# Edge heads: half of batch 0's loads moved behind the block's start, the coarse scales' loads cut in six pieces

### What does this kernel compute?

```python
# layer "scale" (three scales of the image: 1, 1/2, 1/4 of its side)
for i, scale in enumerate((1, 2, 4)):
    xs = avg_pool(x, scale)
    q, k, v = split(pointwise(depthwise3x3(xs)));  q, k = q + pos(xs), k + pos(xs)
    attn = softmax(einsum('bhdn,bhdm->bhnm', q, k) / 16 ** 0.5)
    outputs.append(resize(einsum('bhnm,bhdm->bhdn', attn, v)))
out = fusion_w @ concatenate(outputs) + fusion_b

# layer "edge" (1024 tokens of each of the 4 images)
scores = einsum('bihd,bjhd->bhij', q, k) / 4 + col_bias     # a bias per head and key
out = einsum('bhij,bjhd->bihd', softmax(scores), v) @ Wo + bo
```

### What was edited?

`HeadsFirst.load` takes a half s. The scales' input block calls it for both halves, as before. The edge layer's input block calls it for half 0 alone (with the bias rows); half 1 is loaded at the head of SP's list in heads3. The wait for `cleared` (POOL's filling of the rows of ones) stays in front of the bias load, and a second one stands before the loop over g. `HeadsEarly.load` takes a part i and j (0: q and v, 1: k), and heads0 issues one such piece behind `load_v` of each of the groups 1 to 6.

```diff
@@ HeadsFirst
-    def load(self, sp):
-        for s in range(2):
-            self.load_qk(sp, 0, s, self.qk_loaded[s])
-            if s == 0:
-                sp.wait_ge(self.cleared, 2)
-                if self.bias_parts is not None:
-                    sp.dma_start(self.ks[STACK:STACK + 3, :], self.bias_parts.rearrange("l h n -> l (h n)")).then_inc(self.biased, 16)
-            self.load_v(sp, 0, s)
+    def load(self, sp, s):
+
+        self.load_qk(sp, 0, s, self.qk_loaded[s])
+        if s == 0 and self.bias_parts is not None:
+            sp.wait_ge(self.cleared, 2)
+            sp.dma_start(self.ks[STACK:STACK + 3, :], self.bias_parts.rearrange("l h n -> l (h n)")).then_inc(self.biased, 16)
+        self.load_v(sp, 0, s)
@@ HeadsEarly
-    def load(self, sp):
+    def load(self, sp, i, j):
+
         n, LB = self.n, self.LB
-        for i in range(B // LB):
-            part = slice(i * LB * n, (i + 1) * LB * n)
-            for parts, dram, slots in ((self.qs, self.scratch.q, Q_PART), (self.ks, self.scratch.k, K_PART)):
-                for slot, level in enumerate(slots):
+        part = slice(i * LB * n, (i + 1) * LB * n)
+        parts, dram, slots = ((self.qs, self.scratch.q, Q_PART), (self.ks, self.scratch.k, K_PART))[j]
+        for slot, level in enumerate(slots):
...
+        if j == 0:
             sp.dma_start(self.vs[:, i * LB:(i + 1) * LB], self.scratch.v[i * LB:(i + 1) * LB].rearrange("b p t c -> p b t c")).then_inc(self.v_loaded[i], 16)
@@ many_heads_attention, SP
             else:
+                if first.bias_parts is not None:
+                    first.load(sp, 1)
+                sp.wait_ge(cleared, 2)
+                pieces = [(one, i, j) for one in later for i in range(B // one.LB) for j in range(2)]
                 for g in range(2 * B):
...
-                    if 1 <= g <= len(later):
-                        later[g - 1].load(sp)
+                    if 1 <= g <= len(pieces):
+                        one, i, j = pieces[g - 1]
+                        one.load(sp, i, j)
@@ conv_head_inputs, SP
-                    first.load(sp)
+                    for s in range(2):
+                        first.load(sp, s)
@@ head_inputs, SP
                 if b == 2:
-                    first.load(sp)
+                    first.load(sp, 0)
```

More of the change, by code:

```diff
@@ L636, in __init__ @@
         self.v_loaded = [m.nc.alloc_semaphore(f"{name}_v_loaded{i}") for i in range(B // self.LB)]
-    def load(self, sp):
+    def load(self, sp, i, j):
         n, LB = self.n, self.LB
-        for i in range(B // LB):
-            part = slice(i * LB * n, (i + 1) * LB * n)
-            for parts, dram, slots in ((self.qs, self.scratch.q, Q_PART), (self.ks, self.scratch.k, K_PART)):
-                for slot, level in enumerate(slots):
-                    to = parts[slot * HD:(slot + 1) * HD, :].rearrange("r (g n) -> r g n", g=8)[:, :, part]
-                    sp.dma_start(to, dram[level].rearrange("(g r) b n -> r g (b n)", r=HD)[:, :, part]).then_inc(self.qk_loaded[i], 16)
+        part = slice(i * LB * n, (i + 1) * LB * n)
+        parts, dram, slots = ((self.qs, self.scratch.q, Q_PART), (self.ks, self.scratch.k, K_PART))[j]
+        for slot, level in enumerate(slots):
+            to = parts[slot * HD:(slot + 1) * HD, :].rearrange("r (g n) -> r g n", g=8)[:, :, part]
+            sp.dma_start(to, dram[level].rearrange("(g r) b n -> r g (b n)", r=HD)[:, :, part]).then_inc(self.qk_loaded[i], 16)
+        if j == 0:
             sp.dma_start(self.vs[:, i * LB:(i + 1) * LB], self.scratch.v[i * LB:(i + 1) * LB].rearrange("b p t c -> p b t c")).then_inc(self.v_loaded[i], 16)
```

### What does the profiler show before the change?

One profiled execution on the slowest core, in us unless ns is written; L12 is line 12 of the kernel. 1 busy time (PEld: TensorE's weight loads), 2 busy tenths in 40 slices (PEclk: granted clock), 3 DMA queues, 4 the chain that ended last, 5 costly groups with the idle time before them and its releaser, 6 DMA issues. The chain is left out here.

```text
span 2144.1 us, 29779 instructions
## 1 busy us (share of the span) xinstructions
PE 1690.9 (79%) x9116; PEld 861.6 (40%) x9116; DVE 1399.3 (65%) x2755; ACT 988.8 (46%) x1816; POOL 257.6 (12%) x272
## 2 busy tenths in 40 slices
PE   4998697997999965758776199633799999975798
PEld 3776342222232222335555088512122232225476
DVE  4752698886888857356665134365788888845566
ACT  2554232565677742014533066423167776762243
POOL 1010201000000000000221545410001100100000
PEclk9999897898999977779987599857599999996799
DMA  2270174084234100103000131219123222200000
GB/s 81 103 121 1 36 149 167 1 122 78 51 62 65 25 11 1 29 27 98 17 16 13 43 109 56 66 49 217 59 31 65 58 50 51 50 14 1 20 0 39
DMA packets 114817, 120.85 MB, mean 56 GB/s; under 512 B 22980, under 2 KB 88972, under 8 KB 113692
## 3 DMA queue, kind: packets, MB, share of 16 engines
q1 hardware_dynamic: 101118, 102.07, 21.4%
q0 software_dynamic: 13600, 17.58, 2.8%
HBM read 77.38 MB, written 41.75 MB: 56 GB/s over the span
## 5 line engine op out<-in xcount | busy, mean ns | idle before, releaser
L953 DVE TENSOR_REDUCE heads_mx<-heads_n_bank 128x1 f32<-128x1024 f32 (+2 forms) x536 | 625.3, 1206 | 148.1 <-PE heads_n_bank L836 144.5
L934 ACT ACTIVATE heads_prob<-heads_t_bank 128x512 f32<-128x512 f32 (+1 forms) x1064 | 549.6, 601 | 365.1 <-PE heads_t_bank L855 364.8
L836 PE MATMUL heads_n_bank<-scale_ks,scale_qs 96*128 96x512 bf16 (+2 forms) x608 | 182.4, 395 | 41.1 <-PEq L43 24.7
L836 PE MATMUL heads_n_bank<-edge_ks,edge_qs 99*128 99x512 bf16 x512 | 164.2, 405 | 52.3 <-PEq L43 41.0
L855 PE MATMUL heads_t_bank<-scale_qs,scale_ks 99*128 99x512 bf16 (+2 forms) x608 | 173.1, 373 | 18.4 <-DMA scale_qs<-heads_mrows 14.9
L869 PE MATMUL heads_o_bank<-heads_prob,scale_vs 128*32 128x512 f32 (+2 forms) x1216 | 152.5, 576 | 13.0 <-DVE scale_out L971 11.7
L855 PE MATMUL heads_t_bank<-edge_qs,edge_ks 102*128 102x512 bf16 x512 | 155.3, 382 | 3.8 <-ACT heads_prob L934 3.8
L869 PE MATMUL heads_o_bank<-heads_prob,edge_vs 128*32 128x512 f32 x1024 | 136.4, 605 | 0.1
L836 PEld LDWEIGHTS heads_n_bank<-scale_ks,scale_qs 96*128 96x128 bf16 (+1 forms) x608 | 49.0, 105 | 185.8 <-issue 102.7
L836 PEld LDWEIGHTS heads_n_bank<-edge_ks,edge_qs 99*128 99x128 bf16 x512 | 39.5, 99 | 187.5 <-issue 117.1
L855 PEld LDWEIGHTS heads_t_bank<-scale_qs,scale_ks 99*128 99x128 bf16 (+1 forms) x608 | 58.5, 103 | 121.4 <-ACT heads_prob L934 55.9
(11 more groups left out here) (331 smaller groups left out, 2555.8 us busy)
## 6 DMA issues: line engine op xcount, KB each, us to landing
edges_text<-edges_targets SPq DMA_DIRECT2D x16, 512.0 KB, 3.7
scale_qs<-scale_q_parts SPq DMA_DIRECT2D x60, 128.0 KB, 5.1
scale_ks<-scale_k_parts SPq DMA_DIRECT2D x60, 128.0 KB, 7.2
heads_wide<-heads_inverse_d POOLq DMA_DIRECT2D x14, 512.0 KB, 8.5
edge_qs<-edge_q_parts SPq DMA_DIRECT2D x48, 128.0 KB, 4.3
edge_ks<-edge_k_parts SPq DMA_DIRECT2D x48, 128.0 KB, 6.4
routed_x<-attn_zeros SPq DMA_DIRECT2D x2, 2600.0 KB
experts_xs<-routed_x SPq DMA_DIRECT2D x16, 325.0 KB
```

What stands on the lines that cost most here:

```text
L836: last = pe.matmul(ps[0:TN, at_:at_ + CH], query(b, slice(0, KB), s, h, j, t * TN, TN), key(b, slice(0, KB), s, j, i * CH, CH), start=True ...
L934: act.activation(to[:], t_ps[score_bank(of, place, g)[0]][0:TN, 0:HP * CH], ACT.Exp, scale=scale).then_inc(exped, 1)
L953: dve.tensor_reduce(mx[:, u % UC:u % UC + G], scores, AX.X, ALU.max, negate=True).then_inc(first_used, 1)
```

### What were the times without the change?

| what | us |
|---|---|
| median of 3 runs | 2147.29 (2143.82 to 2149.95) |
| the profiled execution | 2145.99 |
| its span, first to last instruction | 2144.1 |
| PE busy in the span | 1690.9 (79%) |
| DVE busy | 1399.3 (65%) |
| ACT busy | 988.8 (46%) |
| POOL busy | 257.6 (12%) |

### What was expected?

DMA waits were taken to bound two places, the edge input block's end and scale 0's second batch: -13.8 - 16.7 + 3.4 = -27.1 us, giving 2118.9 on the profiled execution and 2120.2 us against the median, range 2112 to 2129.

### Did it help?

The kernel now needs 1.1% less time.

The changed kernel took 2127.01 us (median of 4 runs, 2123.01 to 2127.82) beside 2145.64 for the kernel before (4 runs, 2143.82 to 2149.95): 18.6 us less. The ratio is 0.9887, 95% interval 0.9867 to 0.9908; the quotient of the two medians, 0.9913, lies just above it. Timed again on another chip it was 0.9896 (0.9881 to 0.9911), 22.0 us by the medians. The forecast was 2120.2 us, its range 2112 to 2129.

What follows compares the result with a forecast made beforehand.

Steps and rivals of the forecast that it cites:

- the two places: End of the edge attention's input block and scale 0's attention, where the diff moves DMAs; savings of 13.8 and 16.7 us.
- the sum: Whole kernel: -13.8 for the edge block, -16.7 for the stall, +3.4 for collisions, together -27.1 us.
- the stall: Scale 0's attention, second batch's first group: TensorE waits for row DMAs queued behind 26 loads; 16.7 us, all to go.
- the collisions: Scale 0: DVE's cast held until POOL's multiplication ends; two expected for one before, 3.4 us each, net +3.4.
- signs of being wrong: Waits for edge_qs or edge_ks at slot 16, late row DMAs, or first edge matmul after 1500 less scale 0's saving.
- Edge input block: Edge attention's input block: loading only half 0 before batch 2's stores saves 13.8 us, capped at 19.8.
- The moved half: Head of the edge attention block: half 1's 13 DMAs land before the first row transfers and cost nothing.
- grazing: Scale 0, 0.75 MiB pieces: POOL's multiplication at +17.7 to +20.0 barely reaches the cast at +19.75; not counted as collision.
- four collisions: Rival, scale 0: 0.75 MiB pieces collide too; three or four collisions, 2123.6 or 2127.0 us; chance 0.20.
- The lock: Scale 0: VectorE and GpSimd share an exclusive port pair, held for a whole instruction, so the cast ends with POOL's multiplication.
- Slower: Rival, scale 0: each of six pieces holds the next row DMAs, at 7 us apiece about 2159 us; chance 0.02.
- the edge saving missing: Rival, edge input block: slowed stores or instruction fetches shrink the 13.8 to a few us, about 2132; chance 0.05.

Runs made afterwards that it cites:

- e6: The changed kernel with SP issuing each piece only after POOL's heads_wide of that group has landed; median 2115.42 us, ratio 0.9853 to the kernel before.
- e12: The changed kernel run a third time, unaltered, beside the kernel before on another chip; its profiled execution took 2121.08 us.

### Why was the prediction right?

- **Direction and range**: right. The result lies 7 us above the forecast and inside its range. By the table the two places gave 28.0 us in the mean where the sum says 27.1, but that closeness is in part luck: as the points below show, the stall and the collisions were both set too small, and the two errors have opposite signs. In the profiled pair the stages between took 8.1 us more (663.57 and 671.66); the forecast took them to be constant because it read one profile. They also brought one of the prediction's own signs of being wrong: the first edge matmul came at 1493.36, later than 1500 less the 15.0 that scale 0 saved. Counted from the first edge store the block was right, 48.3 us where the forecast's 1498.1 gives 47.0.
- **Edge input block, 13.8 us**: 12.5 in the first pair, 13.4 in the mean of the table. The half's transfers set the end, as worked out from the landing of the stores. Batch 2's stores landed 23.2 us after the first load where "some 22" was said.
- **The moved half, nothing**: right. No wait for it in the attention block, where TensorE's longest is 1.1 us, for DVE; its 13 DMAs were issued between 1493.17 and 1500.75, 16 us before the first rows.
- **The stall, 16.7 us**: gone, as said, and the groups run at 23.4 (23.75 across a batch's end) apart from the casts. Its size was read from a profile where it was at its smallest; the mean of the four is 19.4.
- **Collisions, two for one, +3.4**: this step failed in its count and in its price, and the errors cancel in the pair of profiles. It interpolated POOL's wait by the MiB beside it and gave 13.6 us for 0.75 MiB; measured were 14.20 and 14.47, close to the 14.86 and 15.20 of 1.25 MiB, so all four pieces of scale 1 collide. Its own +17.7 to +20.0 already reached past the cast's start at +19.75; it set this grazing at nothing. Scale 2's pieces gave 12.36 and 12.14, as said. The price, fixed at 3.4 each though the loss lasts as long as the overlap does, took the cast of the one collision seen, 1.89, and the clock that fell behind it; measured were casts of 0.88 to 1.90 and no fall in that profile, and each interval lost its cast's length less 0.17. The four cost 4.8 us there, the forecast's two 6.8. The "four collisions" rival had the count right, at 13.6 for the four where the five profiles gave 4.3 to 10.4, 6.5 in the mean. And the collision of the kernel before was at its dearest in the profile read, 3.4 us: in the three other profiles that cast took 0.64 to 0.90 and the two intervals lost 0.5 to 0.8. So in the means the collisions added 5.2 us (6.5 less 1.3), not 3.4, and the stall that they are set against was 19.4, not 16.7: 14.2 saved, near the forecast's 13.3.
- **The lock**: in each of groups 1 to 4, in all five profiles of the changed kernel, the long DVE instruction ends within 0.05 us of POOL's multiplication, and with POOL done before it (e6) it takes 0.17. That DVE waits for POOL to end is shown. That the cause is an exclusive port pair is what the Trainium skill says ("SBUF — State Buffer", section "SBUF: two separate sides"); these runs agree with it and don't tell it from another reason to wait.
- **Slower, and the edge saving missing**: neither came; TensorE waited for no row DMA in any of six groups, and the next block's start shows no new wait.

### What carries over to other kernels?

Where a block ends with SP waiting for its stores, a load that stands between them is paid by everybody (here 12.5 to 13.4 us for the half that moved), so load there only what the next block reads at its start. Cut a long run of prefetches so that the small DMAs that an engine waits for never queue behind it; then look at who else's DMA the pieces now share the queues with, and put them behind its landing. Price stages, not whole kernels: where untouched stages wander by a third of what the change is worth, as here, take several profiles of either kernel before blaming the change.

### What did the runs show of the hardware?

Identical stages of identical code took 663 to 673 us from execution to execution, for both kernels, and no row read here names the cause. A tiny cast of 0.17 us takes up to 2.35 when it meets a POOL multiplication of 2.35, as in e12:

```profile
565.21 2.35 POOL L918 TENSOR_TENSOR scale_out<-scale_out,heads_wide 128x1024 f32 x1 [15.64 <-DMA heads_wide<-heads_inverse_d]
...
565.25 2.35 DVE L655 CAST heads_mparts<-heads_mx 128x16 bf16<-128x16 f32 x1
```

POOL's wait for its broadcast DMA grows with what SP has just issued, but far less than in proportion to the bytes. Over all profiles here it was 7.1 to 8.3 us with no load beside it (behind group 7: SP loads six halves, behind groups 1 to 6, not seven), 7.6 to 10.0 with `load_v` alone, 10.5 to 13.2 with a piece of scale 2 (0.375 or 0.625 MiB) behind that, 13.9 to 15.8 with 0.75 to 1.25 MiB, and 17.1 to 21.8 with the 26 loads of 2.5 MiB. What the bytes do and what the number of DMAs does was not tried apart.
